# Edge ranking by a running row of room, and ten pre-seeded message slots, in a relational graph layer

### Which function is being tuned?

```python
# x: 625 x 512; heads (src), tails (dst), rel: 20625 edges; W_rel: 16 x 512 x 512; all float32
h_self = input @ W_self.T + b_self
H_all = jnp.einsum('rod,nd->rno', W_rel, input) + b_rel[:, None, :]      # 16 relations
msg_to_heads = H_all[rel, tails]
msg_to_tails = H_all[rel + R, heads]
agg = segment_sum(msg_to_heads, heads, 625) + segment_sum(msg_to_tails, tails, 625)
x = _layernorm(x + relu(h_self + agg))
```

### Which lines change?

The counting is taken out. A table gets a row of its own (row 0, edges move to rows 1 to 125) that holds the room left in each bucket. Two columns (a *pair*) are ranked by one matmul of 240 columns, which also yields, in row 0, what the pair leaves of the room; ScalarE writes that row into the next pair's table, so 83 matmuls form a chain through ScalarE. The tables lie by column and not by bucket, so the broadcast operand of the comparison now has a stride of zero innermost. Ten slots (50 groups) are seeded and none is left to the stage between, which goes; GpSimd has no part in these. VectorE takes all of their low parts, and unpacks the sorted edges and writes the one-hots of the first A beside groups 42 to 49; TensorE builds the first A behind groups 45 to 49. The number of rounds is worked out from the room left over at the end.

```diff
-HALVES = 2
-HQ = QUADS // HALVES
+STREAMS = 2
+PAIRS = (ET + STREAMS - 1) // STREAMS
 ET_R = QUADS * QUAD
+ROWS = EP + 1
...
-G2 = 4
-W_DVE = 2 * G2
-W_POOL = SINGLES - W_DVE
+G2 = 5
+W_SEEDED = 2 * G2
...
+SORTED_AT = QUADS
+UNIT_AT = {SEEDED - NB + u: u for u in range(NB)}
+HOT_AT = {SORTED_AT: 0, SORTED_AT + 1: 1} | {n: u + 2 for n, u in UNIT_AT.items()}
...
+                pool.wait_ge(h_t, rnd * GPR + 2 * NB + NB)
+                pool.sem_inc(h_lo, 2 * NB)
                 pool.wait_ge(h_t, rnd * GPR + SEEDED + NB)
-                pool.sem_inc(h_lo, SEEDED)
-                for gg in range(2 * NB):
-                    low_w(rnd, G2, gg)
-                    low(rnd * GPR + G2 * 2 * NB + gg, G2 * 2 + gg // NB, gg, gg % NB)
...
+                def take_room(t):
+                    q, a = (t - 1) // 2, (t - 1) % 2
+                    act.wait_ge(rank_mm, rnd * PAIRS + t)
+                    act.wait_ge(hot_done, rnd * QUADS + t // 2 + 1)
+                    nc.scalar.activation(hot[0:1, t // 2, t % 2 * PW:(t % 2 + 1) * PW],
+                                         bank[rank_bank(q)][0:1, a * PW:(a + 1) * PW],
+                                         ACT.Relu, scale=-1.0).then_inc(room_done, 1)
...
+                    if n - 1 in UNIT_AT:
+                        unit_out(rnd * UPR + UNIT_AT[n - 1], UNIT_AT[n - 1], 0)
+                    if 2 * n + 1 < PAIRS:
+                        take_room(2 * n + 1)
+                    if n == OVER_HOT:
+                        act.wait_ge(move_mm, rnd * QUADS + UNDER_H)
                     act.wait_ge(h_mm, rnd * GPR + n + NB + 1)
                     nc.scalar.activation(
                         Hb[:, n // NB, n % NB, 0, :], bank[n % NB][:, :], ACT.Copy).then_inc(h_hi, 1)
-                act.wait_ge(move_mm, rnd * QUADS + QUADS)
-                G = G2
-                for s in range(20):
-                    if s % 2:
-                        gg = s // 2
-                        w_scale(rnd, G, gg)
-                    if s in A0_SLOTS:
-                        hb = A0_SLOTS.index(s)
-                        unit_out(rnd * UPR + hb, hb, 0)
-                    if s % 2:
-                        w_high(rnd, G, gg)
-                        high(rnd * GPR + G * 2 * NB + gg, G * 2 + gg // NB, gg, gg % NB)
...
+                    if 2 * n + 2 < PAIRS:
+                        take_room(2 * n + 2)
+                unit_out(rnd * UPR + NB - 1, NB - 1, 0)
+                for m in range(NB):
+                    act.wait_ge(h_t, rnd * GPR + SEEDED + m + 1)
+                    nc.scalar.activation(bank[m][:, :], acc[:, m, :], ACT.Copy).then_inc(acc_in, 1)
...
-                v.tensor_tensor(hot[0:EP, quad_slot(q), :].rearrange("p (b c) -> p b c", c=QUAD),
-                                iota_quad[0:EP, :].rearrange("p (b c) -> p b c", c=QUAD),
-                                key[:, q * QUAD:(q + 1) * QUAD].unsqueeze(1).to_broadcast([EP, BUCKETS, QUAD]),
-                                ALU.is_equal).then_inc(hot_done, 1)
-            def take_totals(rnd, h):
-                dve.wait_ge(count_mm, rnd * HALVES + h + 1)
-                v.tensor_copy(totals, b_count[h][0:1, 0:QW]).then_inc(totals_done, 1)
-            def take_bases(rnd, h):
-                dve.wait_ge(base_mm, rnd * HALVES + h + 1)
-                dve.wait_ge(base_done, rnd * HALVES + h)
-                v.tensor_scalar(base_f, b_count[h][0:HQ + 1, 0:QW], offset[0:HQ + 1, :], BASE_LOW,
-                                ALU.add, ALU.max).then_inc(base_step, 1)
-                v.tensor_reduce(most[0:1, h:h + 1],
-                                b_count[h][0:1, 0:QW].rearrange("p (b c) -> p b c", c=QUAD)[:, :, QUAD - 1],
-                                AX.X, ALU.max).then_inc(base_step, 1)
-                dve.wait_ge(base_step, (rnd * HALVES + h) * 2 + 1)
-                v.tensor_scalar(base[:, h, :], base_f, BASE_HIGH, None, ALU.min).then_inc(base_done, 1)
+                return v.tensor_tensor(hot[:, q, :].rearrange("p (c b) -> p c b", c=QUAD),
+                                       iota_quad[0:ROWS, :].rearrange("p (c b) -> p c b", c=QUAD),
+                                       key[:, q * QUAD:(q + 1) * QUAD].unsqueeze(2)
+                                       .to_broadcast([ROWS, QUAD, BUCKETS]),
+                                       ALU.is_equal).then_inc(hot_done, 1)
             def take_ranks(rnd, q):
-                dve.wait_ge(rank_mm, rnd * QUADS + q + 1)
-                v.tensor_reduce(rank[:, q * QUAD:(q + 1) * QUAD],
-                                bank[rank_bank(q)][0:EP, 0:QW].rearrange("p (b c) -> p c b", c=QUAD),
+                pairs = min(2, PAIRS - 2 * q)
+                dve.wait_ge(rank_mm, rnd * PAIRS + 2 * q + pairs)
+                dve.wait_ge(room_done, rnd * PAIRS + min(2 * q + 3, PAIRS))
+                v.tensor_reduce(rank[:, q * QUAD:q * QUAD + pairs * STREAMS],
+                                bank[rank_bank(q)][0:ROWS, 0:pairs * PW].rearrange("p (c b) -> p c b", b=BUCKETS),
                                 AX.X, ALU.max).then_inc(rank_done, 1)
...
+            def count_rounds(rnd):
+                last = PAIRS - 1
+                v.tensor_reduce(most[:, :], bank[rank_bank(last // 2)][0:1, last % 2 * PW:(last % 2 + 1) * PW],
+                                AX.X, ALU.max).then_inc(round_step, 1)
+                dve.wait_ge(round_step, rnd * 4 + 1)
+                v.tensor_scalar(over[:, :], most[:, :], CAP + 0.5 - ROOM, None, ALU.is_gt).then_inc(round_step, 1)
+                dve.wait_ge(round_step, rnd * 4 + 2)
+                v.tensor_tensor(rounds_f[:, :], rounds_f[:, :], over[:, :], ALU.add).then_inc(round_step, 1)
+                dve.wait_ge(round_step, rnd * 4 + 3)
+                dve.wait_ge(rounds_read, rnd * 4 + 1)
+                v.tensor_copy(rounds_i[:, :], rounds_f[:, :]).then_inc(rounds_done, 1)
+                dve.wait_ge(rank_done, rnd * QUADS + QUADS)
+                v.tensor_scalar(gone[:, 0:PAIRS * STREAMS], rank[:, 0:PAIRS * STREAMS], FIRST_PLACE + CAP - 0.5,
+                                NO_BUCKET, ALU.is_lt, ALU.mult).then_inc(round_step, 1)
+                dve.wait_ge(round_step, rnd * 4 + 4)
+                v.tensor_tensor(key[:, 0:PAIRS * STREAMS], key[:, 0:PAIRS * STREAMS], gone[:, 0:PAIRS * STREAMS],
+                                ALU.max).then_inc(key_done, 1)
+            with dve.Fori(0, reg) as rnd:
+                dve.wait_ge(out_done, rnd * (16 * OUTS) + 1)
+                gate(dve)
+                dve.wait_ge(key_done, rnd + 1)
+                one_hot(rnd, 0)
+                dve.wait_ge(hot_done, rnd * QUADS + 1)
+                v.memset(hot[0:1, 0, 0:PW], ROOM).then_inc(room_done, 1)
+                for q in range(1, HOT_LEAD):
+                    one_hot(rnd, q)
+                for n in range(SEEDED):
+                    w_turn(rnd, n // (2 * NB), n % (2 * NB))
+                    dve.wait_ge(h_hi, rnd * GPR + n + 1)
+                    v.tensor_tensor(Hb[:, n // NB, n % NB, 1, :], bank[n % NB][:, :],
+                                    Hb[:, n // NB, n % NB, 0, :], ALU.subtract).then_inc(h_t, 1)
+                    if n < QUADS:
+                        take_ranks(rnd, n)
+                        if n + HOT_LEAD < QUADS:
+                            one_hot(rnd, n + HOT_LEAD)
+                        place(rnd, n)
+                    if n == SORTED_AT:
+                        take_sorted(rnd)
+                    if n in HOT_AT:
+                        one_hots(rnd * UPR + HOT_AT[n], HOT_AT[n], HOT_AT[n] % 2)
+                    if n == SORTED_AT - 1:
+                        count_rounds(rnd)
...
-                def count(q):
-                    h, i = q // HQ, q % HQ
+                def ranks(t):
+                    q, a = t // 2, t % 2
                     pe.wait_ge(hot_done, rnd * QUADS + q + 1)
-                    if i == 0:
-                        pe.wait_ge(rank_done, rnd * QUADS)
-                    last = nc.tensor.matmul(b_count[h][0:HQ + 1, 0:QW], step_m[0:EP, i:i + HQ + 1],
-                                            hot[0:EP, quad_slot(q), :], start=i == 0, stop=False,
-                                            skip_group_check=True)
-                    if i == HQ - 1:
-                        last.then_inc(count_mm, 1)
-                def add_totals(h):
-                    pe.wait_ge(totals_done, rnd * HALVES + h + 1)
-                    gate(pe)
-                    for c in range(QUAD - 1):
-                        later = QUAD - 1 - c
-                        to = b_count[h][0:HQ + 1, 0:QW].rearrange("m (b c) -> m b c", c=QUAD)[:, :, c + 1:QUAD]
-                        of = totals.rearrange("o (b c) -> o b c", c=QUAD)[:, :, c:c + 1]
-                        last = nc.tensor.matmul(to, ones_f[:, :], of.to_broadcast([1, BUCKETS, later]),
-                                                start=False, stop=c == QUAD - 2, skip_group_check=True)
```

(142 more changed lines are left out.)

72 lines of the change are left out of this document (8 added, 64 removed).

### What does the profiler show before the change?

How to read it: one execution, slowest core, us unless ns; L and a number is a source line. 1 busy time by engine, 2 the same in 40 slices (tenths; PEclk the granted TensorE clock), 3 DMA queues, 4 the chain that set the end, 5 groups by cost and what they waited for, 6 DMA issues and landing times.

```text
span 476.4 us, 7614 instructions
## 1 busy us (share of the span) xinstructions
PE 462.6 (97%) x2363; PEld 229.6 (48%) x2363; DVE 291.3 (61%) x715; ACT 172.3 (36%) x334; POOL 94.9 (20%) x90
## 2 busy tenths in 40 slices
PE   7999999999999996999999999999999999999994
PEld 5433355555555542554454455454544455455542
DVE  4987699999999599944534542543444454443016
ACT  5543443443443334734214213413413322421305
POOL 2000000000000045615303502512421521530000
PEclk9999999999999997999999999999999999999998
DMA  8711203203203204141230230131141111039103
GB/s 288 262 46 69 88 25 111 89 24 110 89 23 112 88 16 138 46 121 30 50 104 14 51 116 14 36 116 28 36 116 28 33 30 28 14 126 61 28 0 110
DMA packets 34657, 34.65 MB, mean 73 GB/s; under 512 B 27709, under 2 KB 27876, under 8 KB 32454
## 3 DMA queue, kind: packets, MB, share of 16 engines
q1 hardware_dynamic: 32028, 29.61, 22.8%
q10 hardware_dynamic: 2602, 4.71, 3.0%
HBM read 26.43 MB, written 1.28 MB: 58 GB/s over the span
## 4 chain that ended last, share of the span: by engine, by line
PE 93%; issue 2%; POOL 2%; DMA 1%; DVE 0%; ACT 0%; ACTq 0%; SPq 0%; POOLq 0%; DVEq 0%
PE bank L894 42%; PE bank L1062 36%; PE bank L942 4%; PE bank L998 4%; PE bank L912 2%; PE bank L963 2%; PE bank L990 2%; DMA wf<-in_w_self_dram 1%; POOL whl L425 1%; POOL Hb L415 1%; PE bank L919 1%; PE bank L977 1%; ACTq L610 0%; DVE stats L852 0%; DVE Hb L774 0%
## 5 line engine op out<-in xcount | busy, mean ns | idle before, releaser
L894 PE MATMUL bank<-whl,XT 128*128 128x512 f16 x960 | 222.0, 382 | 1.8 <-POOL whl L425 1.8
L1062 PE MATMUL bank<-Hb 128*128 (+1 forms) x800 | 183.4, 379 | 0.0
L894 PEld LDWEIGHTS bank<-whl,XT 128*128 128x128 f16 x960 | 93.9, 99 | 114.4 <-issue 7.5
L1062 PEld LDWEIGHTS bank<-Hb 128*128 128x128 f16 x800 | 78.0, 98 | 86.2
L425 POOL TENSOR_TENSOR whl<-wf,whl 128x512 f16<-128x512 f32 x32 | 37.4, 1167 | 237.1 <-ACT whl L493 237.1
L740 DVE TENSOR_TENSOR oh<-iota,edges 128x768 f16<-128x768 f16 x40 | 40.1, 1003 | 67.9 <-PE bank L942 67.8
L745 DVE TENSOR_SCALAR oh<-iota,edges 128x210 f16<-128x210 f16 x240 | 79.0, 399 | 0.0
L415 POOL TENSOR_TENSOR Hb<-t,Hb 128x512 f32 (+1 forms) x40 | 55.3, 1384 | 93.4 <-ACT Hb L515 93.4
L515 ACT ACTIVATE Hb<-t 128x512 f32 (+1 forms) x40 | 25.2, 629 | 111.9 <-DVE t L686 111.9
L686 DVE SCALAR_TENSOR_TENSOR t<-bias,bank 128x512 f32<-128x512 f32 x40 | 27.1, 684 | 61.1 <-PE bank L894 61.0
L544 ACT ACTIVATE Hb<-bank 128x512 f16<-128x512 f32 x40 | 23.9, 597 | 79.5 <-PE bank L894 79.5
(11 more groups left out here) (79 smaller groups left out, 182.7 us busy)
## 6 DMA issues: line engine op xcount, KB each, us to landing
wf<-in_w_dram SPq DMA_DIRECT2D x17, 1024.0 KB, 4.8
bias<-in_b_dram ACTq DMA_DIRECT2D x17, 256.0 KB, 3.1
Hb<-in_xt_dram SPq DMA_DIRECT2D x4, 320.0 KB, 5.7
wf<-in_w_self_dram SPq DMA_DIRECT2D x4, 256.0 KB, 5.9
Hb<-in_x_dram SPq DMA_DIRECT2D x1, 1024.0 KB
out_dram<-Hb SPq DMA_DIRECT2D x4, 256.0 KB
Hb<-Hb SPq DMA_TRANSPOSE x40, 2.6
Hb<-in_b_self_dram SPq DMA_DIRECT2D x1, 256.0 KB, 9.4
```

Source lines behind the costliest of these rows:

```text
L894: last = nc.tensor.matmul(dest[:, :], XT[:, k, xh, m * P:(m + 1) * P], whl[:, wslot, wh, k * D:(k + 1) * D], start=(k, xh, wh) == mm[0] an ...
L1062: last = nc.tensor.matmul(bank[nb][:, :], lhs[:, kb, nb * P:(nb + 1) * P], Hb[:, ds(slot + d, 1), kb, hl, :].rearrange("p a d -> p (a d)") ...
```

### How fast was the old version?

| | before |
|---|---|
| median of 3 runs | 476.72 us (476.45 to 477.7) |
| profiled execution, its time / its span | 478.24 / 476.4 us |
| TensorE busy | 462.6 us (97%) |
| VectorE busy | 291.3 us (61%) |
| ScalarE busy | 172.3 us (36%) |
| GpSimd busy | 94.9 us (20%) |
| one seeded group on TensorE (12 matmuls, line 894) | 2.59 us |
| one unit of A on TensorE (line 942, 6 matmuls) | 4.3% of the chain for 40 units |
| ranking matmuls, line 990 / moving matmuls, line 998 | 42 / 165 |
| VectorE, mean of one: low part of H (L774) / weight low part (L660) / one-hot table (L697) | 688 / 681 / 399 ns |
| waits of TensorE: for ScalarE L523 / for GpSimd L425 | 2.6 / 1.8 us |

### Did it help?

Run time went down by 4.6%.

The changed kernel takes 455.12 us (455.04 to 455.75 in four runs) against 477.05 us beside it: ratio 0.9543, 95% interval 0.9526 to 0.956, so 21.9 us or 4.6% faster.

A forecast was written before the change was run, and what follows sets the result against it. TensorE was taken to bound the kernel where the change acts: 476.7 - 12.5 (counts and totals) - 8.5 (hand-over) = 455.7, plus 9.5 of charges = 465.2, about 465 us; range 457 to 473 us, 8 times in 10.

The forecast's parts named there:

- the matmuls that move the edges: In the sorting, the moving matmuls stay as they are, so nothing was taken off for them.
- the charges: 9.5 us added back to 455.7 us: 3 VectorE's pace, 3 waits behind group 42, 2 last unit, 1.5 clock.
- The counting matmuls: In the sorting, 42 counting matmuls and 12 for totals go, 10.0 + 3.2 us busy, taken as 12.5 us.
- the hand-over: From sorting to the first A: 5.1 us idle and about 3.4 us of clock removed, 6.5 us charged back.
- VectorE's pace: Over 42 groups, VectorE needs 3.4 us less some overlap against TensorE's 3.2 us a group; 3 us charged.
- strongest rival: ScalarE's 83-step chain and fuller VectorE hold 42 groups to 3.7 us, 20 us more, near 482 us; no separate chance given.
- the last unit: At the hand-over, the last unit's way through ScalarE costs 2 us.
- the one-hots of the first A at 3 us a set: Behind group 42, unpacking and seven sets, with low parts, press into eight groups of 2.6 us; 3 us of waits.

### Why the prediction missed, and by what

**The main cause of the gain is matmul time taken off TensorE: 12.6 us of counting and totals that are gone, as forecast, and 8.9 us by which 165 matmuls that stayed became shorter, which was not.** The step of the forecast that failed is that second one. It held that the matmuls that move the edges "stay", and took nothing off for them. They stay in number and size, but the new table layout lets them read their 120 elements side by side instead of four apart, and one goes from 108 to 53 ns. In the kernel before, with this read alone altered, the time fell from 477.95 to 469.63 us (ratio 0.9823), while consecutive moves still added to the same PSUM columns, so the alternation between two halves of the bank, which the change also brought, is not what did it. In the changed kernel with this read alone put back to four apart the time rose from 455.12 to 460.21 us. The forecast looked at what the layout does to VectorE's write and not at what it does to TensorE's read of the same table.

With the moves at their old cost the changed kernel would thus have ended at 460.2 us, inside the range of 457 to 473 us and still 5 us under the forecast. Those 5 us are in the charges, taken in turn below.

**The counting matmuls: right.** 42 counts and 12 matmuls for totals were priced at 12.5 us. In the timeline of the kernel before, the distances to the next start give 9.4 us for the counts and 3.1 us for the totals; one place of each:

```profile
38.22 0.98 PE L963 MATMUL bank<-Hb,step_m 125*22 125x480 f16 x4
39.13 1.62 PE L977 MATMUL bank<-t,ones_f 1*22 1x360 f32 x6
40.69 2.76 PE L894 MATMUL bank<-whl,XT 128*128 128x512 f16 x12
```

Removing 38 of the counts alone brought 5.7 us, since TensorE then waited 2.1 us for a table and for the copy of the totals; the change drops the totals too, and with them these waits. Fewer counts and moves that read side by side, both in the kernel before, took 14.6 us off (478.42 to 463.8 us). The rest, up to the 21.9 us, is the totals, the waits for them and the hand-over, less what the new order costs; no run removed the totals alone.

**VectorE's pace: near in size, but by luck.** In mid-sorting the kernel goes by groups: the 12 matmuls of one product and the sorting work of one table beside them. The forecast set VectorE's 3.4 us a group, less some overlap, against 3.2 us of TensorE work with slow moves, and charged 3 us. (It took the table at 0.6 us; the row that it names, 1157 ns for 768 columns, gives 0.72 us for 480, and the table took 0.65 us.) At that price of the moves VectorE costs nothing: with moves four apart the changed kernel took 460.21 us, and 460.41 us when the tables were also written in the old operand order, at 399 ns instead of 653 ns. Only with the fast moves does VectorE hold TensorE back: there the cheaper tables took the time from 455.12 to 451.38 us, 3.7 us. So of the 8.9 us that the moves saved, 5.1 us came through. The forecast's strongest rival, 3.7 us a group and 482 us in all, did not come: the moves beside the third group start at 29.30 us and those 39 groups later at 150.47 us, 3.1 us a group. That the chain of 83 ranking steps through ScalarE does not bind is shown by the run with cheaper tables, where the chain is whole and TensorE busy for 20.00 of 20 us in mid-sorting. What the forecast did not price is TensorE's wait, 1.2 us, for the first row of room (the row of a table that holds what is left in each bucket).

**The hand-over: overcharged.** The hand-over is the stretch in which sorting ends and the first matrix A is built. The forecast took off 8.5 us (5.1 us of waits, and 3.4 us of clock, reckoned as if TensorE had worked through all 20 us at 0.83) and put 6.5 us back (3 us of waits for VectorE, 2 us for the last unit, 1.5 us of clock). In the kernel before, the timeline shows three waits and then a slow group:

```profile
169.97 0.72 PE L942 MATMUL bank<-oh 128*128 128x210 f16 x6 [0.76 <-DVE oh L745]
...
181.57 0.72 PE L942 MATMUL bank<-oh 128*128 128x210 f16 x6 [2.56 <-ACT Hb L523]
184.06 6.65 PE L894 MATMUL bank<-whl,XT 128*128 128x512 f16 x18 [1.76 <-POOL whl L425]
190.54 0.71 PE L942 MATMUL bank<-oh 128*128 128x210 f16 x6
191.09 4.05 PE L894 MATMUL bank<-whl,XT 128*128 128x512 f16 x18
```

Eighteen matmuls take 190.54 - 184.06 = 6.5 us after the waits and 194.98 - 191.09 = 3.9 us a moment later, so the clock cost 2.6 us in this execution. That size varies: at the same place, behind nearly the same waits, the eighteen took 5.6, 5.9 and 6.7 us in the three other kernels made from it. The changed kernel at the same point:

```profile
159.39 2.76 PE L839 MATMUL bank<-whl,XT 128*128 128x512 f16 x12 [0.50 <-DVE whl L623]
...
165.69 0.72 PE L877 MATMUL bank<-oh 128*128 128x210 f16 x6 [0.40 <-ACT Hb L481]
...
177.49 2.34 PE L955 MATMUL bank<-Hb 128*128 x10 [1.66 <-ACT bank L525]
```

There are waits of 2.6 us in place of 5.1 us, and no loss of clock in place of 2.6 us. So 2.6 us came back where 6.5 us were charged. The forecast took the one-hots of the first A at 3 us a set (what VectorE writes for one unit of A, seven operations); they took (8.5 + 10.7) / 9 = 2.1 us by VectorE's rows from 25 to 190 us:

```profile
L695 DVE TENSOR_SCALAR oh<-iota,edges 128x210 f16<-128x210 f16 x54 | 10.7, 269 | 0.0
L690 DVE TENSOR_TENSOR oh<-iota,edges 128x768 f16<-128x768 f16 x9 | 8.5, 950 | 4.7 <-PE bank L877 4.6
```

The last-unit wait behind ScalarE was foreseen (2 us, measured 1.66). This part is read from the two traces; no run altered the hand-over by itself.

**The sum again with measured terms:** forecast 465.2 us, less 3.0 (no cost of VectorE's pace while the moves are slow), less 3.9 (6.5 us charged at the hand-over, 2.6 us measured), plus 0.8 (clock of before 2.6 and not 3.4 us), plus 1.2 (first wait for the room row): 460.3 us, against 460.21 us measured with the moves four apart. The fast moves then give 8.9 us and VectorE's pace takes 3.7 us back: 455.1 us, against 455.12 us. That it closes so well is partly chance, since the clock term varies between executions (1.7 to 2.8 us in four traces) and the forecast starts from 476.7 us where the traced execution took 478.24 us.

### What carries over to other kernels?

When a layout changes, price every reader and writer of the tile and not only the one at hand: here one layout cost VectorE 254 ns a table (42 of them) and saved TensorE 55 ns a matmul (165 of them). With the old order of both the tables and the moves' reads the changed kernel took 460.41 us, with the new order of both 455.12 us: the saving won because TensorE was the bound, and VectorE's part of it showed only once TensorE was fast. Price pipelined matmuls by the distance between starts; where it is well above columns over clock (here 108 ns against 120 / 2.4 = 50 ns), look at the step of the moving operand. And when a wait is named after the last link of a chain, relieve the engine that is busy all the time before blaming the chain.

### What did the runs show of the hardware?

- A matmul with 120 moving float16 columns repeated every 105 to 108 ns with its elements 8 bytes apart, and every 53 ns with them side by side; over all eight kernels the mean duration was 283 to 285 ns with the one read and 215 ns with the other. No other step was tried. The Trainium skill, page "SBUF — State Buffer", in the note on cachelines in section "Door 1: The DMA port swizzle (why `[64,N]` ≈ `[32,N]`)", says that two hits per line of 16 bytes keep full bandwidth and that 16-bit elements can be strided for free up to 8. A step of four gives two hits per line, and by that rule the moves would have stayed at 53 ns before and the gain of the moves would be nothing; the traces differ, and the measurement decides.
- VectorE's comparison of 128 x 210 float16 took a mean of 501 ns up to 210 us in the kernel before, where GpSimd was busy at the hand-over, and 269 ns in the changed kernel up to 190 us, where GpSimd is idle at the hand-over. No run isolated this.
- The granted clock fell to 0.83, a mean over times at 2.4 GHz and at 1.2 GHz, in the stretch from 180 to 200 us in the kernel before, after TensorE had waited 0.76, 2.56 and 1.76 us within 15 us, and stayed at 1.00 in the changed kernel, with waits of 0.50, 0.40 and 1.66 us.
